# A transformer block with a mixture of experts on eight cores: tokens turned on TensorE, gathers spaced, key weights loaded by halves of columns

## The chip, the cores and the metric

The kernel runs on all 8 cores of one Trainium2 chip. Each core works alone on its share; nothing passes between cores. The metric is the device time of the slowest core in microseconds (us). A core has five engines with queues of their own: TensorE (PE, matmuls; PEld is its weight load), VectorE (DVE), ScalarE (ACT), GpSimd (POOL) and SyncE (SP). SP and POOL also issue DMAs. Each queue works in order, so an instruction that waits holds up all that stand behind it on its engine. Transfers issued from SP run on the DMA queue q1, those issued from POOL (among them all that cast, and the indirect gathers) on q0.

## The reference

`x` is [4, 8192, 1024] in f32. Biases are zero and the layer-norm gains one in the data, but the kernel computes with them.

```python
xn = layernorm(x)
# attention with elu features, linear in the sequence
h = layernorm(xn) * g1 + b1
q, k, v = split(h @ qkv_w.T)                 # 16 heads of 64
q, k = elu(q) + 1, elu(k) + 1
kv = k.T @ v ; ksum = sum(k)                 # per head, over all 8192 tokens
attn = (q @ kv) / (q @ ksum + 1e-6)
y1 = xn + attn @ proj_w.T + proj_b
s = y1 + gelu(layernorm(y1) @ fc1.T + b) @ fc2.T + b     # hidden 4096
# mixture of experts on xn: 2 shared experts, 2 of 16 routed
shared = (silu(xn @ wg_s) * (xn @ wu_s)) @ wd_s
w, idx = top2(softmax(xn @ router_w)), normalised
routed = sum over the two of w * (silu(xn @ wg_r[e]) * (xn @ wu_r[e])) @ wd_r[e]
out = x + s * silu(shared + routed)
```

## The kernel before

Core c takes batch c // 2 and owns one half of its sequence, 4096 tokens in 32 tiles of 128 (NO) or 8 groups of 512 (NG). Keys and values are computed for all 64 tiles (NT) of the batch, the other half's tiles only for kv. Weights and x come as f32 from HBM; matmuls run in bf16. The order of every engine's queue is written out by hand; `count` names the events and `w.wait_ge` waits for one. Results of matmuls rotate over five PSUM banks in the first stage (`UNITS`, `PLACE`, `free`): a unit may start once the unit five places before it has been read.

The stages in order, with their times on core 7:

1. Key weights and keys (0 to 100). SP loads the eight chunks of wk (`wf_at("k", k)`, L408 to L410), then x tiles 0 to 2 (three buffers xb), the router's weights, the chunks of wv and small constants; POOL loads the first group of transposed x (xt). VectorE and ScalarE cast the chunks in turn (L961, L1484). TensorE multiplies each cast chunk with replicated gains and biases (L552), `centre` (L975) then rewrites wk centred, half a row of columns (h) at a time, and products of tiles 0 to 3 follow (L613). VectorE's order (L1041 on) mixes centring with `stats`, `keys`, `features` and `norm`; `norm(t)` frees an x buffer, so SP loads x tile t + 3 behind it (L427).
2. Keys and values of tiles 4 to 63 (100 to 595). On tiles 44 to 59 the routing slots are made into a list of tokens: POOL writes two masks per slot half (`slot_low`, L1791, two operations each, 128 of them in all), VectorE one (`slot_high`), TensorE multiplies them (L691). On tiles 60 and 61 POOL makes the diagonals `diag(0)` and `diag(1)`, which a matmul of PE waits for, and loads wp.
3. Queries, attention and projection (595 to 861), in steps s. VectorE adds the residual (`residual`), ScalarE normalises (`norm2`, L1616), SP stores y1 and h2 to HBM (L446 to L457). There are three buffers of h2, so norm2 of tile i waits for the store of tile i - 3. POOL loads the shared experts' weights in steps 28, 44 and 60, and at step 67 issues token gather 0, weight gathers 0, 1, 2 and token gather 1 (L1874); weight gather 3 and token gathers 2 and 3 follow after the last step.
4. The routed stage (861 to 1543): RT = 79 steps j. A step is one tile of 128 routed tokens: `routed_gate_up`, `routed_down` of the step before, `turn_tokens` of the next (eight 128x128 transposes into bank 5, L839), and one or two shared units (`SHARED`: gate/up of group g, "gu", or down, "dn", sixteen matmuls each), with `turn_mid` between. POOL gathers the tokens' rows two steps ahead and the expert weights (1.5 MB in bf16) when a walk moves on to another expert, and loads parts of fc1. The shared units need xn turned: xnt, two buffers of one group. SP turns it by DMA transposes of 128 rows from HBM (`turn_x`, L438): the first eight between the stores of stage 3, the others, four at a time, when the last gate/up unit of group g has run (`after_unit`, L474). The same queue of SP stores the routed results (`store_y`, L460, two buffers yr) and the shared ones.
5. The dense layers (1543 to the end): fc1 with gelu and fc2, TensorE without gaps, and the sum of all parts.

In stage 4, buffers sgs, mrt and yr lie over y1 and h2 of stage 3, which is why ScalarE's first silu waits for the last stores of y1 and h2 (L1662 to L1664), and the first copies of mrt for those of h2 (L1424).

Of the kernel before, what the change touches and what calls it, by code (L numbers as in the profile page):

```python
# [117 lines left out]
UNITS = [("k_mean", 0, 0), ("k_bias", 0, 0), ("k_bias", 0, 1), ("k_mean", 0, 1)]  # L118
UNITS += [("k", t, 0) for t in range(4)]
# [68 lines left out]
def units_of(j):  # L188

    n = len(SHARED) - FIRST_UNITS  # L190
    return FIRST_UNITS + n * j // RT, FIRST_UNITS + n * (j + 1) // RT


def write_program(nc, count, stack, pb):
# [146 lines left out]
    wrb += [Mem(nc, yreg + 48 * KB, yreg + 64 * KB).alloc("wrb2", [128, 6144], BF16)]  # L341
    xg = [Zc.alloc(f"xg{i}", [128, D], BF16) for i in range(4)]
    wrb += [Zc.alloc("wrb3", [128, 6144], BF16)]
# [4 lines left out]
    mrt = [Zc.alloc(f"mrt{i}", [128, 256], BF16) for i in range(2)]  # L348
    yr = [Zc.alloc(f"yr{i}", [128, D], BF16) for i in range(2)]
# [51 lines left out]
    def sync(e):  # L401
# [6 lines left out]
        for k in range(8):  # L408
            e.dma_start(out=wf_at("k", k), in_=wkT[k * 128:(k + 1) * 128, :]).then_inc(
                *count(f"wk_load{k}", "wk_loaded", k, by=16))  # L410
# [5 lines left out]
        for t in range(3):  # L416
            load_x(t)
# [48 lines left out]
        def after_unit(u):  # L466
# [22 lines left out]

        for j in range(RT):  # L490
# [49 lines left out]
    def tensor(t):  # L540
# [11 lines left out]
        for k in range(8):  # L552
            w.wait_ge("wk_cast", k)
            for h in range(2):
                rhs = wk.ap()[:, k * D + h * 512:k * D + h * 512 + 512]
                t.matmul(pb[3 * h][:, :], grep.ap()[:, k * 128:(k + 1) * 128], rhs,
                         start=k == 0, stop=k == 7).then_inc(*count("pe", "mean", "k", k, h))
                t.matmul(pb[1 + h][:, :], brep.ap()[:, k * 128:(k + 1) * 128], rhs,
                         start=k == 0, stop=k == 7).then_inc(*count("pe", "bias", "k", k, h))
        for h in range(2):  # L560
            count.same(("unit", "k_mean", 0, h), ("mean", "k", 7, h))
            count.same(("unit", "k_bias", 0, h), ("bias", "k", 7, h))

# [49 lines left out]
        for tile in range(4):  # L613
            product("k", tile, 0)
        for tile in range(2):
# [218 lines left out]

        def shared_unit(n):
            kind, g, q = SHARED[n]
            (gate_up if kind == "gu" else down)(n, g, q)

# [1208 lines left out]
```

## Time and profile before

| | us |
|---|---|
| median of 3 runs | 2445.44 (2442.46 to 2461.25) |
| the profiled execution | 2441.35 |
| its span, slowest core (7) | 2439.8 |
| its fastest core (0) | 2387.8 |
| TensorE busy (core 7) | 2249.9 (92%) |
| VectorE, ScalarE, POOL busy | 1055.7, 836.2, 634.4 |

The span runs from the first to the last instruction of a core; the execution's time is that of the slowest core and a little around it. A busy share is an average over five stages with different limits. A wait is told as "engine, tile, line <- the engine, tile, line that ended it". SPq, POOLq and so on are the engines' issuing queues; "to landing" is the time from a DMA's issue until all of its data have arrived. In the chain of waits each piece is what the end waited for at that moment.

### The profile page before, as it was taken

The page shows a single profiled execution, that of the slowest core. Times are in us where ns is not written, and L with a number is a line of the kernel's source. Part 1 is how long each engine was busy: PE and PEld are TensorE (multiplying, and loading weights), DVE is VectorE, ACT ScalarE, POOL GpSimd, SP SyncE. Part 2 cuts the span into 40 slices and gives each one's busy share as a digit, 9 for nine tenths or more (in the row PEclk, how much of TensorE's full clock was granted, in tenths as well). Part 3 has the DMA queues.
Part 4 walks back from the last instruction along what each step waited for, and adds up shares of the span by engine and source line. Part 5 has one row for each costly group of instructions (what it writes and reads, how often), then busy time and mean ns, then how long its engine had stood idle before and what let it go on. Part 6 is the DMA issues. An engine that isn't in the chain of part 4 may idle for free.

```text
span 2439.8 us, 33621 instructions; the slowest of 8 cores (2387.8 to 2439.8 us)
## 1 busy us (share of the span) xinstructions
PE 2249.9 (92%) x11607; PEld 1057.1 (43%) x11607; DVE 1055.7 (43%) x1729; ACT 836.2 (34%) x1357; POOL 634.4 (26%) x612
## 2 busy tenths in 40 slices
PE   4899999898799949919999999999999999999998
PEld 1355544444344424404444444444444444444443
DVE  4667778665898812202222222132415041322414
ACT  1343433333688723303333333313131222213130
POOL 2003322775444213202222222111202021111202
PEclk9999999999899979959999999999999999999999
DMA  8485554344487476996786764931413132231412
GB/s 211 116 177 132 141 109 92 82 96 70 74 137 157 123 158 140 132 78 143 170 164 151 169 131 118 203 107 53 138 45 128 35 121 69 87 104 52 129 44 86
DMA packets 189301, 284.99 MB, mean 117 GB/s; under 512 B 88080, under 2 KB 113040, under 8 KB 186832
## 3 DMA queue, kind: packets, MB, share of 16 engines
q0 software_dynamic: 59648, 118.54, 28.1%
q1 hardware_dynamic: 129488, 164.31, 23.5%
q8 instruction: 96, 1.57, 0.3%
q14 instruction: 69, 0.57, 0.1%
HBM read 467.84 MB, written 71.04 MB: 221 GB/s over the span
## 4 chain that ended last, share of the span: by engine, by line
PE 82%; DVE 4%; DMA 4%; SPq 4%; POOL 2%; issue 2%; ACT 1%; DVEq 0%; POOLq 0%; ACTq 0%
PE pb L915 18%; PE pb L933 18%; PE pb L581 14%; PE pb L813 8%; PE pb L862 5%; PE pb L725 4%; PE pb L827 4%; PE pb L769 4%; SPq L440 4%; PE pb L881 3%; PE pb L850 1%; DMA y_d<-y 1%; DMA wkf<-wkT 1%; PE pb L603 1%; POOL ohl L1799 1%
## 5 line engine op out<-in xcount | busy, mean ns | idle before, releaser
L915 PE MATMUL pb<-h2t,fc 128*128 128x512 bf16 x2048 | 445.0, 380 | 3.8 <-DVE h2t L1437 3.8
L933 PE MATMUL pb<-fc,ge 128*128 128x512 bf16 x2048 | 443.3, 379 | 0.0
L915 PEld LDWEIGHTS pb<-h2t,fc 128*128 128x128 bf16 x2048 | 200.8, 98 | 246.8 <-issue 6.4
L933 PEld LDWEIGHTS pb<-fc,ge 128*128 128x128 bf16 x2048 | 200.4, 98 | 241.6
L1717 ACT ACTIVATE ge<-pb,f1c 128x512 bf16<-128x512 f32 x256 | 176.0, 688 | 294.4 <-PE pb L915 294.4
L581 PE MATMUL pb<-wk,xt 128*128 128x512 bf16 x1024 | 236.4, 383 | 7.1 <-DVE kp L1018 4.9
L581 PE MATMUL pb<-wv,xt 128*128 128x512 bf16 x1024 | 235.1, 381 | 3.3 <-DVE wv L982 3.0
L1946 POOL TENSOR_TENSOR tt<-tt,y1d 128x1024 f32<-128x1024 f32 x32 | 67.9, 2121 | 521.1 <-DVE tt L1463 521.1
L1457 DVE SCALAR_TENSOR_TENSOR th<-th,acc 128x1024 f32<-128x1024 f32 x32 | 39.2, 1224 | 377.5 <-ACT th L1728 377.5
L1859 POOL DMA_INDIRECT wrb<-wr,widx x79 | 78.7, 997 | 442.0 <-PE pb L850 427.0
L1728 ACT ACTIVATE th<-acc 128x1024 f32<-128x1024 f32 x32 | 33.7, 1054 | 374.1 <-DVE acc L1449 374.1
L862 PE MATMUL pb<-wrb,xgt 128*128 128x512 bf16 x632 | 151.0, 382 | 2.3 <-DMA wrb<-wr,widx 2.3
L813 PE MATMUL pb<-xnt,wgsb 128*128 128x512 bf16 x512 | 122.4, 382 | 32.5 <-DVE mids L1392 32.5
L1505 ACT ACTIVATE ke<-kp,col 128x512 bf16<-128x512 f32 x128 | 91.9, 722 | 173.5 <-DVE kp L1018 173.4
L581 PEld LDWEIGHTS pb<-wk,xt 128*128 128x128 bf16 x1024 | 97.6, 98 | 123.6 <-issue 16.9
L1018 DVE SCALAR_TENSOR_TENSOR kp<-pb,ss,kb 128x512 f32<-128x512 f32 x128 | 95.2, 749 | 124.7 <-PE pb L581 121.3
L581 PEld LDWEIGHTS pb<-wv,xt 128*128 128x128 bf16 x1024 | 97.9, 98 | 113.4 <-issue 9.2
L1392 DVE TENSOR_TENSOR mids<-pb,sgs 128x512 bf16<-128x512 f32 x64 | 44.2, 692 | 231.9 <-PE pb L871 166.3
L1922 POOL DMA_INDIRECT r<-yr_d,slot x64 | 70.1, 1095 | 224.4 <-DVE acc L1449 200.3
L725 PE MATMUL pb<-xt,wq 128*128 128x512 bf16 x512 | 123.6, 386 | 1.0 <-ACT vb L1525 1.0
L769 PE MATMUL pb<-P,fq 128*128 128x512 bf16 x512 | 119.8, 379 | 2.3 <-DVE fq L1337 2.3
L813 PE MATMUL pb<-xnt,wusb 128*128 128x512 bf16 x512 | 120.9, 379 | 0.0
(192 smaller groups left out, 2773.7 us busy)
## 6 DMA issues: line engine op xcount, KB each, us to landing
xb<-x SPq DMA_DIRECT2D x64, 512.0 KB, 4.3
xt<-xT POOLq DMA_DIRECT2D x24, 1024.0 KB, 11.7
yr_d<-yr SPq DMA_DIRECT2D x79, 256.0 KB, 2.7
xo<-x SPq DMA_DIRECT2D x32, 512.0 KB, 3.4
out<-xo SPq DMA_DIRECT2D x32, 512.0 KB, 2.6
xn_d<-xn SPq DMA_DIRECT2D x32, 256.0 KB, 2.6
y_d<-y SPq DMA_DIRECT2D x32, 256.0 KB, 4.1
h_d<-h SPq DMA_DIRECT2D x32, 256.0 KB, 5.5
```

Source lines behind the costliest of these rows:

```text
L440: e.dma_start_transpose(out=_t3(xnt[g % 2].ap(), 512)[:, :, q * 128:(q + 1) * 128], in_=xn_d[t0:t0 + 128, :]).then_inc(*count(f"xnt_load{g ...
L581: last = t.matmul(bank[:, :], xt[g % 2].ap()[:, k * 512 + q * 128:k * 512 + q * 128 + 128], weights.ap()[:, k * D + h * 512:k * D + h * 51 ...
L725: last = t.matmul(pb[n % 3][:, :], wq.ap()[:, k * D + c * 128:k * D + c * 128 + 128], xt[g % 3].ap()[:, k * 512:(k + 1) * 512], start=k == ...
L769: last = t.matmul(pb[5 + m % 3][:, :], fq[g % 3].ap()[:, c * 512 + q * 128:c * 512 + q * 128 + 128], P.ap()[:, c * D + h * 512:c * D + h * ...
L813: last = t.matmul(pb[pair + b][:, :], weights.ap()[:, k * D + m * 128:k * D + m * 128 + 128], xnt[g % 2].ap()[:, k * 512:(k + 1) * 512], s ...
L827: last = t.matmul(pb[pair + h][:, :], mid_at(g, k)[:, q * 128:q * 128 + 128], wdsb.ap()[:, k * D + h * 512:k * D + h * 512 + 512], start=k ...
L862: last = t.matmul(pb[4][:, :], xgt[j % 2].ap()[:, c * 128:(c + 1) * 128], wrb[BUF[j]].ap()[:, c * 512:(c + 1) * 512], start=c == 0, stop=c ...
L915: last = t.matmul(pb[m % 4][:, :], fc1.ap()[:, c * HID + o * 128:c * HID + o * 128 + 128], h2t.ap()[:, c * 512:(c + 1) * 512], start=c == ...
L933: last = t.matmul(pb[4 + 2 * (i % 2) + h][:, :], ge.ap()[:, k * 512 + q * 128:k * 512 + q * 128 + 128], fc2.ap()[:, k * D + h * 512:k * D ...
L1018: v.scalar_tensor_tensor(kp[n % 3].ap(), pb[PLACE["k", t, h] % 5][:, :], s_of(t, 1), kb1.ap()[:, h * 512:(h + 1) * 512], op0=ALU.mult, op1 ...
L1505: s.activation(ke[n % 3].ap(), kp[n % 3].ap(), AF.Exp, bias=c_of(C_NEG1)).then_inc(*count("act", "exp_k", n))
L1717: s.activation(ge.ap()[:, o * 512:(o + 1) * 512], pb[o % 4][:, :], AF.Gelu, bias=f1c.ap()[:, o:o + 1]).then_inc(*count("act", "gelu", 32 * ...
```

## The change

- *Tokens turned on TensorE.* For groups 2 to 7, SP loads rows of xn (plain 256 KB loads into two buffers xr) and TensorE turns each 128-row tile by eight transposes (`turn_rows`), ahead of a step's first shared unit and in the bank pair of the unit that follows; VectorE copies the bank to xnt (`turned_rows`). `ROWS_AT` says at which steps: 24 of them, two steps apart within a group, from step 5 to 62. The 24 DMA transposes of `after_unit` go; the first eight (groups 0 and 1) stay.
- *Gathers spaced.* At step 67 token gather 0 and weight gather 0 are issued, at step 71 token and weight gather 1; weight gathers 2 and 3 follow after the last step, then wds (before: step 60), then the loop, with the tokens of step j + 2 ahead of the weights of step j.
- *Memory and waits.* wrb3 moves behind the small buffers, so sgs and mrt lie over neither y1 nor h2. The first silu and the first mrt copies wait for no store; weight gather 3 waits for the last four y1 and last three h2 stores, and so, for h2, do the first two copies to yr.
- *Masks.* Half of the POOL masks (L1799) are written by VectorE. wp is loaded ahead of `diag(1)`.
- *Key weights by halves.* wk is loaded as 16 transfers of 128 x 512 instead of 8 of 128 x 1024, all of half 0, x tiles 0 and 1, half 1, x tile 2. Casts, mean and bias products and centring go by halves, the second half's behind the first tiles' products of the first half.

```diff
-UNITS = [("k_mean", 0, 0), ("k_bias", 0, 0), ("k_bias", 0, 1), ("k_mean", 0, 1)]
-UNITS += [("k", t, 0) for t in range(4)]
+UNITS = [("k_mean", 0, 0), ("k_bias", 0, 0), ("k", 0, 0), ("k", 1, 0), ("k", 2, 0)]
+UNITS += [("k_mean", 0, 1), ("k_bias", 0, 1), ("k", 3, 0)]
...
+ROWS_AT = {step_of(("gu", g - 2, 7)) + 1 + 2 * q: 4 * g + q for g in range(2, NG) for q in range(4)}
...
-    wrb += [Mem(nc, yreg + 48 * KB, yreg + 64 * KB).alloc("wrb2", [128, 6144], BF16)]
+    Yc = Mem(nc, yreg + 48 * KB, yreg + 64 * KB)
+    wrb += [Yc.alloc("wrb2", [128, 6144], BF16)]
+    xr = [Yc.alloc(f"xr{i}", [128, D], BF16) for i in range(2)]
...
+        def load_wk(h):
+            for k in range(8):
+                e.dma_start(out=wf_at("k", k)[:, h * 512:(h + 1) * 512],
+                            in_=wkT[k * 128:(k + 1) * 128, h * 512:(h + 1) * 512]).then_inc(
...
-        for t in range(3):
-            load_x(t)
+        load_x(0)
+        load_x(1)
+        load_wk(1)
+        load_x(2)
...
-            elif q == 7 and g + 2 < NG:
-                w.wait_ge("gu", g, 7)
-                w.wait_ge("xn_stored", (g + 2) // 2 * 8 + 7)
-                for p in range(4):
-                    turn_x(g + 2, p)
...
+        def load_rows(n):
+            if n >= 2:
+                w.wait_ge("rows_turned", n - 2)
+            elif n == 0:
+                w.wait_ge("q", NG * 8 - 1)
+                for k in range(4):
+                    w.wait_ge("xn_stored", 8 * k + 7)
+            i = ROWS[n]
+            e.dma_start(out=xr[n % 2].ap(), in_=xn_d[i * 128:(i + 1) * 128, :]).then_inc(
+                *count(f"xr_load{n % 2}", "rows", n, by=16))
...
             if j >= 2:
                 store_y(j - 2)
+            if j >= 1 and j - 1 in ROWS_AT:
+                n = ROWS.index(ROWS_AT[j - 1]) + 2
+                if n < len(ROWS):
+                    load_rows(n)
...
-        for tile in range(4):
+        for tile in range(3):
             product("k", tile, 0)
+        key_means(1)
+        product("k", 3, 0)
...
+        def turn_rows(n, u):
+            wait_shared_read(w, u - 1)
+            w.wait_ge("rows", n)
+            bank = pb[2 * ((u + 1) % 2)].bitcast(BF16)
+            for c in range(8):
+                last = t.transpose(bank[:, c * 128:(c + 1) * 128], xr[n % 2].ap()[:, c * 128:(c + 1) * 128],
+                                   identb.ap())
...
+            if j in ROWS_AT:
+                turn_rows(ROWS.index(ROWS_AT[j]), a)
             shared_unit(a)
...
         centre("k", 0)
-        centre("k", 1)
         stats(0)
+        cast_keys(1)
         keys(0, 0)
         stats(1)
         features(0, 0)
+        centre("k", 1)
         norm(0)
...
+            v.tensor_scalar(ohl[n % 8].ap()[:, 128:256], iotab.ap(),
+                            small((S, E2)[n % 2])[:, i:i + 1], c_of(C_PCOL), op0=ALU.is_equal,
+                            op1=ALU.mult).then_inc(*count("dve"))
...
+        def turned_rows(n, u):
+            g, q = ROWS[n] // 4, ROWS[n] % 4
+            w.wait_ge("rows_turned", n)
+            w.wait_ge("gu", g - 2, 7)
+            v.tensor_copy(_t3(xnt[g % 2].ap(), 512)[:, :, q * 128:(q + 1) * 128],
+                          _t3(pb[2 * ((u + 1) % 2)].bitcast(BF16)[:, :], 128)).then_inc(
...
                 else:
                     w.wait_own()
-                    w.wait_ge("y1_stored", NO - 1)
-                    w.wait_ge("y1_stored", NO - 2)
-                    w.wait_ge("h2_stored", NO - 4)
                 s.activation(sgs[n % 2].ap(), pb[pair][:, :], AF.Silu).then_inc(
...
             elif j == 3:
-                w.wait_ge("y1_stored", NO - 4)
-                w.wait_ge("h2", NO - 4)
+                for k in range(4):
+                    w.wait_ge("y1_stored", NO - 1 - k)
+                for k in range(3):
+                    w.wait_ge("h2_stored", NO - 1 - k)
...
             if s == 67:
                 gather_tokens(0)
                 gather_weights(0)
+            if s == 71:
+                gather_tokens(1)
                 gather_weights(1)
-                gather_weights(2)
-                gather_tokens(1)
...
+        gather_weights(2)
         gather_weights(3)
+        w.wait_ge("y1", 47)
+        g.dma_start(out=_t3(wdsb.ap(), D), in_=_rows(wds)).then_inc(
+            *count("wd_load", "wd_loaded", by=16))
         for j in range(RT):
+            if j + 2 < RT:
+                gather_tokens(j + 2)
             if j >= 4:
                 gather_weights(j)
-            if j + 2 < RT:
-                gather_tokens(j + 2)
```

## Rows read from the trace of the kernel before

**Rows 1.** Spans by core: us from first to last instruction, mean TensorE clock

```profile
core 2: 2400.7 us, clock 0.975
...
core 4: 2434.4 us, clock 0.970
```

**Rows 2.** Waits of PE, whole span, core 7: us in total, times, longest us

```profile
PE pb L871 <- ACT xgt L1681: 57.6, 2, 55.4
PE pb L813 <- DVE mids L1392: 32.5, 1, 32.5
...
PE pb L691 <- POOL ohl L1799: 11.9, 9, 2.2
```

**Rows 3.** Waits of PE from 860 to 1550, core 4

```profile
PE pb L871 <- ACT xgt L1681: 21.1, 2, 18.4
PE pb L862 <- DMA wrb<-wr,widx: 19.1, 5, 5.1
```

**Rows 4.** Waits of PE from 860 to 1550, core 2

```profile
PE pb L862 <- DMA wrb<-wr,widx: 9.3, 3, 3.5
```

**Rows 5.** Chain of waits from 1000 to 1110, core 7: start us, us, what

```profile
1036.65 38.45 SPq L440
...
1083.26 5.08 DMA yr_d<-yr
...
1088.91 1.03 ACT xgt L1681
...
1090.44 3.41 PE pb L862 x8
...
1099.61 1.73 PE pb L862 x8
...
1102.20 0.45 PE pb L850 x8
...
1108.80 0.45 PE pb L850 x8
```

**Rows 6.** Timeline of ScalarE near 890: start us, us, instruction, idle before it

```profile
884.67 1.24 ACT L1621 ACTIVATE h<-y,mv 128x1024 bf16<-128x1024 bf16 x1 [12.87 <-DMA h_d<-h]
898.44 1.28 ACT L1665 ACT_TABLE_LOAD   x1 [12.53 <-DMA y_d<-y]
```

**Rows 7.** Timeline of PE from 900 to 915, core 7

```profile
901.34 3.36 PE L813 MATMUL pb<-xnt,wgsb 128*128 128x512 bf16 x8 [32.48 <-DVE mids L1392]
...
914.59 0.61 PE L850 MATMUL pb<-identb,xg 128*128 128x128 bf16 x8
```

**Rows 8.** Single lines: duration ns min/median/max, first and last start us

```profile
L1799 POOL TENSOR_SCALAR ohl<-iotab,rsm,col x64: 775/785/1812, 431.5 to 563.7; 128x128 bf16<-128x128 bf16 x64
...
L956 DVE TENSOR_SCALAR grep<-onesb,g1c x8: 249/250/254, 8.0 to 10.2; 128x128 bf16<-128x128 bf16 x8
...
L850 PE MATMUL pb<-identb,xg x632: 219/219/297, 868.2 to 1524.7; 128*128 128x128 bf16 x158
```

**Rows 9.** DMA issues: count, KB, us to landing; first two from 849.65, 853.47

```profile
wrb<-wr,widx POOLq DMA_INDIRECT x1, 12.9
...
xg<-xn_d,gidx POOLq DMA_INDIRECT x1, 30.9
...
xn_d<-xn SPq DMA_DIRECT2D x32, 256.0 KB, 2.6
...
wdsb<-wds POOLq DMA_DIRECT2D x1, 2048.0 KB, 16.6
...
pjb<-pjb POOLq DMA_DIRECT2D x1, 256.0 KB, 22.3
```

**Rows 10.** Timeline of VectorE at the start, core 7

```profile
29.92 0.69 DVE L963 CAST wk<-wkf 128x1024 bf16<-128x1024 f32 x1 [8.06 <-DMA wkf<-wkT]
...
35.02 0.69 DVE L963 CAST wk<-wkf 128x1024 bf16<-128x1024 f32 x1 [1.84 <-DMA wkf<-wkT]
...
66.92 1.29 DVE L993 BATCH_NORM_STATS2 bst<-xb 128x6 f32<-128x512 f32 x2 [3.64 <-DMA xb<-x]
```

More of the change, by code:

```diff
@@ L191, in units_of, with step_of @@
     return FIRST_UNITS + n * j // RT, FIRST_UNITS + n * (j + 1) // RT
+def step_of(unit):
+    n = SHARED.index(unit)
+    return next(j for j in range(RT) if units_of(j)[0] <= n < units_of(j)[1])
+ROWS_AT = {step_of(("gu", g - 2, 7)) + 1 + 2 * q: 4 * g + q for g in range(2, NG) for q in range(4)}
+ROWS = sorted(ROWS_AT.values())
+assert all(step_of(("gu", g - 2, 7)) + 7 < step_of(("gu", g, 0)) for g in range(2, NG))
 def write_program(nc, count, stack, pb):
@@ L407, in sync @@
         count.same(("small",), ("small", 3))
-        for k in range(8):
-            e.dma_start(out=wf_at("k", k), in_=wkT[k * 128:(k + 1) * 128, :]).then_inc(
-                *count(f"wk_load{k}", "wk_loaded", k, by=16))
+        def load_wk(h):
+            for k in range(8):
+                e.dma_start(out=wf_at("k", k)[:, h * 512:(h + 1) * 512],
+                            in_=wkT[k * 128:(k + 1) * 128, h * 512:(h + 1) * 512]).then_inc(
+                    *count(f"wk_load{k}_{h}", "wk_loaded", k, h, by=16))
+        load_wk(0)
         def load_x(t):
@@ L975, in centre @@
         def centre(kind, h):
-            weights, bank = (wk, pb[3 * h]) if kind == "k" else (wv, pb[5 + h])
+            weights, bank = (wk, pb[PLACE["k_mean", 0, h] % 5]) if kind == "k" else (wv, pb[5 + h])
             w.wait_ge("mean", kind, 7, h)
@@ L1422, in vector @@
                 w.wait_ge("routed_down", j - 2, 1)
-            else:
-                for k in range(4):
-                    w.wait_ge("h2_stored", NO - 1 - k)
             v.tensor_copy(mrt[j % 2].ap(), pb[5].bitcast(BF16)[:, 0:256]).then_inc(
@@ L1687, in routed_out @@
                 w.wait_ge("y_stored", j - 2)
+            else:
+                for k in range(3):
+                    w.wait_ge("h2_stored", NO - 1 - k)
             s.activation(yr[j % 2].ap()[:, 0:512], pb[6][:, :], AF.Copy).then_inc(
@@ L1827, in gpsimd @@
             if t == SBC_AT[1]:
-                diag(1)
                 w.wait_ge("ids", 63)
@@ L1831, in gpsimd @@
                     *count("wp_load", "wp_loaded", by=16))
+                diag(1)
                 for k in range(8):
@@ L1856, in gather_weights @@
             elif j == 3:
-                w.wait_ge("y1_stored", NO - 4)
-                w.wait_ge("h2", NO - 4)
+                for k in range(4):
+                    w.wait_ge("y1_stored", NO - 1 - k)
+                for k in range(3):
+                    w.wait_ge("h2_stored", NO - 1 - k)
             g.indirect_dma_start(
```

68 lines of the change are left out of this document (43 added, 25 removed).

## The prediction

> **What bounds the kernel now.** I read the spans by core first. The cores run the same program on different halves of batches and end up to 52 us apart, and the slowest sets the time. On core 4 the span is 2434.4, on core 2 it is 2400.7 [rows 1]; the page is core 7's, 2439.8. Outside the span lie 2441.35 - 2439.8 = 1.55 us. Everything below is summed against this execution, which is 4.1 us under the median of the runs, 2445.44; I leave that distance out, because it is of the size of the stalls that differ from core to core.
>
> The page has TensorE busy for 92% of the span, so what can be won is its idle 8%, some 190 us. The waits of PE on core 7 [rows 2] name three that the change touches: 57.6 us for the turned tokens (xgt), 32.5 us for the first shared units' results (mids), 11.9 us for the slot masks (ohl). The same view on core 4 and core 2 shows the first of them to be a matter of luck: 21.1 us on core 4 [rows 3], absent on core 2, where only waits for gathered weights are left [rows 4].
>
> The chain of waits explains the first [rows 5]. SyncE's queue issues the DMA transposes of line 440; one issue of the four that follow one another there takes 38.45 us alone. Behind it in the same queue stand the stores of the routed results (yr_d), whose landing 5.08 us later lets ScalarE copy the next yr, turn to xgt and release PE. The cause is therefore a blocked queue, not the transposed data, which would be needed much later.
>
> The second wait: ScalarE is in order. It does the last norm2 at 884.67, after 12.87 us of waiting for a store of h2, and then waits 12.53 us more for the last store of y1 before its first silu at 898.44 [rows 6]; PE goes on at 901.34 [rows 7].
>
> **The change part by part.**
>
> *Transposes on TensorE.* The 24 DMA transposes of groups 2 to 7 go; 24 plain row loads on SP, 24 x 8 = 192 PE transposes and 24 VectorE copies come. A token tile of eight such transposes costs PE 0.45 us in the chain [rows 5], so 24 x 0.45 = +10.8 us on the path. Bounds: below, 10 us if part of it falls into remaining waits; above, each transpose standing alone at 0.219 us [rows 8], 192 x 0.219 = 42 us. I take 10.8, since the row with eight in a run is the same form. The copies: ScalarE's copy of the same 128x1024 bank takes 1.03 us [rows 5]; VectorE is idle for most of this stage, and the next user of the bank comes a whole unit later (sixteen matmuls, 3.5 us at the 1.73 of eight), so they cost PE nothing. If that cover went, they would cost 24 x 1.03 = 25 us. The wait ahead of each turn is for the unit before, whose result was read while PE did the routed matmuls. The row loads are issued two rows ahead; rows stand two steps apart, a step is 6.6 us (1108.80 - 1102.20) [rows 5], so about three steps, 20 us, lie between issue and need.
> What it removes: on core 7 57.6 us, on core 4 21.1, on core 2 nothing; after such a stall eight matmuls took 3.41 instead of 1.73 [rows 5], 1.7 us more to regain.
> A rule speaks against this edit. The Trainium skill, "TensorE: Matmul & The Clock Gate", section "Part 4: PE-mode transpose", has about 275 ns for one in a kernel; that estimate would make it 192 x 0.275 = 53 us and the total 42 us worse than mine. The trace disagrees: eight take 0.45 us.
>
> *Slot masks.* Half of POOL's mask operations (64 of L1799, 0.785 us each) move to VectorE, where one of this form and shape takes 0.25 [rows 8]. Per token tile POOL loses 4 x 0.785 = 3.1 us and VectorE gains 4 x 0.25 = 1.0 ahead of the features that release POOL; net 2.1 us earlier, against waits of at most 2.2 us [rows 2]. Gain between 0 and 11.9 us; I take 10, nearly all, because the longest wait is the net's size. Loading wp ahead of the second diagonal (diag) puts one POOL issue in front of a matmul that waits for it; I keep the 1.9 us not taken for that.
>
> *Start of the routed stage.* The buffers of the first silus no longer lie over y1 and h2, so the 12.53 us wait [rows 6] goes and PE restarts near 901.3 - 12.5 = 888.8; the same waits now stand before the fourth weights gather and the first two yr copies. But ScalarE's norm2 stays in front, and what gates it stays too: the h2 store starves while weight gathers run. Spacing them doesn't end that: gather 0 is issued at the same time and lands after 12.9 us [rows 9], gather 1 follows before it has landed, gather 2 behind norm2 of tile 30, still before gather 1 is through. What is late next is tokens 2. Before, they went out right behind weights 3. Now POOL's queue has: weights 2, weights 3 (waiting for every y1 and h2 store), the whole of wds, then tokens 2. The queue serves in order: tokens 1, issued right behind three weight gathers, landed after 30.9 us, and pjb, 256 KB right behind wq's 2 MB, after 22.3, where a store of that size takes 2.6 [rows 9]. So: last norm2 884.67 + 1.24 [rows 6], its store 2.6, weights 3 out at 888.5; 12.9 for it, 16.6 for wds less some 2 of landing that overlaps [rows 9], 1 for the tokens (an estimate, an eighth of wds is 2): about 917. PE comes to turn_tokens(2) 914.59 - 901.34 = 13.3 us after its restart [rows 7], now near 902, and waits; before, it got there at 914.59. The stall moves: +2 us on core 7. Bounds: all 12.5 us won; 4.4 lost, at 919, if nothing overlaps. I take +1.
>
> *Key weights by halves.* Half of the bytes have landed when the fourth whole chunk could be cast, 29.92, and all at 35.02 [rows 10]: the first centring starts 5 us earlier. Then the second half's casts, means and centring stand between the same VectorE operations, so what of the 5 us reaches the first norm, whose x buffer is loaded again behind it, lies anywhere from 0 to 5. VectorE already waited 3.64 us for just that x tile at 66.92 on core 7 [rows 10], behind DMA queues whose bytes are the same, so most of a gain ends in a longer wait there. The number of DMAs doubles: four whole chunks took 35.02 - 29.92 = 5.1 us, 1.27 each; if a half counted as a whole, the first half would land no earlier and the second 10 us later, about 5 of which the work on the first would cover. Bounds: 5 won, 5 lost. I take 1.5 won, nearer the wait than the free gain.
>
> *Tokens ahead of weights per step, memory moves:* nothing; the order frees the tokens by one POOL issue.
>
> **The sum.** Common to all cores: +10.8 - 10 - 1.5 + 1 = +0.3. Core 7: 2439.8 - 57.6 - 1.7 + 0.3 = 2380.8. Core 4: 2434.4 - 21.1 - 1.7 + 0.3 = 2411.9; some 4 us of its weight waits (19.1) [rows 3] fall next to the transposes, so 2408. Core 2: 2400.7 + 0.3 = 2401. The slowest core decides. I take 2404, between core 2, which has nothing left to guess, and core 4; with 1.55 outside the span, 2405 us, 1.7% under the median.
>
> **The rivals.**
> *Forecast:* the blocked queue goes, the other edits cancel: 2405, between 2395 and 2413. Chance 0.50.
> *The start closes too:* wds does not hold tokens 2 up, or the stores land in the gap between gathers. For it: with only two weight gathers queued at first the stores could slip through. Against it: the rows of the queue in order. All cores gain 12.5 more, 2392 (2378 to 2395). Chance 0.20.
> *A stall stays:* the yr stores starve behind weight gathers and fc1 loads even without transposes, on one unlucky core. For it: a 256 KB tile took 30.9 us behind gathers [rows 9]; against it: core 2 had none [rows 4]. 10 to 25 us more, 2413 to 2430. Chance 0.20.
> *Other side, rows late:* the row loads land late, and now PE itself waits in its own queue. A load as slow as the 30.9 us [rows 9] against 20 us of lead costs 10.9; at all 24 it is 262 us, over 2600. It decides from an average of 40 / 24 = 1.7 us late per row, which turns the gain of 40 into nothing. For it: the load shares DMA engines with the gathers; against it: it moves where the slower transposes were. Chance 0.05.
> *The change doesn't do what it says:* turning on PE costs what each such matmul takes alone, 42 [rows 8] instead of 10.8 us: 2405 + 31 = 2436. Chance 0.05. The Trainium skill's figure on the same page, an estimate, would land near there (2447).
>
> **How the numbers follow.** About 1% is what a measurement of this kernel can tell from no change: 2421 and 2470 are the borders. Faster holds the forecast, the start closing, and a little over half of the third: 0.82. Same holds the rest of the third and the last: 0.14. Slower: 0.04. The range 2382 to 2428 leaves out the last two cases, the tail of the third and the lowest of the second: 0.2.
>
> **What would show it.** No DMA_TRANSPOSE on SP between 900 and 1500 and no PE wait for xgt above 6 us; PE time between a row's first transpose and the unit's first matmul near 0.45; no ohl wait; PE restarting near 889 and then waiting some 15 us for tokens 2 (wait for xg, DMA), the wds load having landed just before; the first centring some 5 us earlier, but the x tile's wait longer and the steady stage beginning at most 3 us earlier. Wrong would be: PE waiting for the rows, a stall that stays behind yr_d, or no wait for tokens 2.

## The result, and the profile after

The changed kernel takes 2417.61 us (median of 3 runs, 2411.48 to 2419.84); the kernel before took 2445.44. The ratio is 0.9894 [0.9844, 0.9943], a gain of 1.1%. Measured again beside later kernels, on another chip, it was 0.9849 [0.9798, 0.99]. A ratio here is a time over that of the kernel before, both run in turn on one chip, with a 95% interval; executions in which the cores of one die ran longer at a lower clock are left out of it. The forecast was 2405.

The spans by core (compare [rows 1]):

```profile
core: us from the first to the last instruction, mean granted TensorE clock
core 0: 2394.5 us, clock 0.980
core 1: 2410.3 us, clock 0.977
core 2: 2401.8 us, clock 0.975
...
core 4: 2418.3 us, clock 0.978
...
core 7: 2387.3 us, clock 0.978
```

Core 7, the slowest before, is now the fastest; it lost 52.5 us. Core 2 stayed where it was. The slowest is core 4. The waits of its TensorE (engine, line, what was waited for: us in total, times, longest) answer to [rows 2, 3]:

```profile
PE pb L916 <- DMA wrb<-wr,widx: 24.6, 9, 6.7
PE pb L852 <- DVE mids L1460: 20.3, 1, 20.3
PE pb L904 <- DMA xg<-xn_d,gidx: 14.0, 1, 14.0
PE pb L738 <- POOL dg L1846: 5.4, 2, 2.7
...
PE pb L925 <- ACT xgt L1763: 0.3, 1, 0.3
...
PE pb L730 <- POOL ohl L1882: 0.3, 1, 0.3
```

The wait for turned tokens (xgt) is gone, here and on every core (at most 2.2 us, on core 6), and so is the one for the masks (ohl). New is one wait of 14.0 us for gathered tokens, xg (12.5 to 16.8 on the other cores). The wait for the first shared units' results (mids) stays, with 20.3 us where core 4 had 36.2. The rest is told best by stages. The table is worked out from the starts of the first matmul of a kind in the trace of each core (the rank product of `ranks`, the first query product, shared unit, down unit and fc1 product), in us:

| stretch | mean of 8 cores, before | after | core 4, before | after | core 7, before | after |
|---|---|---|---|---|---|---|
| start to rank product | 372.1 | 377.0 | 369.2 | 377.8 | 372.9 | 369.6 |
| to first query product | 225.2 | 209.8 | 227.7 | 207.3 | 222.2 | 211.5 |
| to first shared unit | 265.6 | 264.3 | 263.0 | 266.1 | 266.2 | 266.2 |
| to first down unit | 91.8 | 97.1 | 94.0 | 95.3 | 90.2 | 95.9 |
| to fc1 | 557.1 | 555.0 | 582.3 | 573.7 | 591.2 | 545.7 |
| to the end | 897.7 | 897.9 | 898.2 | 898.1 | 897.1 | 898.4 |

Before, the slowest core was made by 57.6 us of luck in the fifth row. After, that is gone, and common gains and losses remain: 15 won at the masks, 5 lost at the first stage, 5 lost at the start of the routed stage. These are one execution of each kernel: measured again, the changed kernel's rank product starts at a mean of 372.0, and core 4 is at 2408.7.

One row's turn, from TensorE's timeline of core 4 (start, duration, line, operation, count):

```profile
1048.71 0.61 PE L904 MATMUL pb<-identb,xg 128*128 128x128 bf16 x8
1049.16 0.61 PE L888 MATMUL pb<-identb,xr 128*128 128x128 bf16 x8
1049.61 3.62 PE L866 MATMUL pb<-wdsb,mids 128*128 128x512 bf16 x16
```

The eight transposes of L888 take 1049.61 - 1049.16 = 0.45 us, as taken from [rows 5], and nothing waits around them.

### The profile page after: what moved, and what is told of

Same layout as the page of the kernel before. It is cut to its first block, busy times and chain, and to the rows that moved or that the text cites. A ratio compares the mean times of both kernels' runs of the same rounds, so it can differ in the third digit from the quotient of the medians.

```text
span 2418.3 us, 34111 instructions; the slowest of 8 cores (2387.3 to 2418.3 us)
## 1 busy us (share of the span) xinstructions
PE 2268.7 (94%) x11799; PEld 1068.6 (44%) x11799; DVE 1089.0 (45%) x1821; ACT 837.5 (35%) x1361; POOL 581.4 (24%) x548
## 3 DMA queue, kind: packets, MB, share of 16 engines
q0 software_dynamic: 59648, 118.54, 27.9%
## 4 chain that ended last, share of the span: by engine, by line
PE 82%; DMA 10%; DVE 5%; issue 2%; ACT 1%; POOL 1%; SPq 0%; DVEq 0%; POOLq 0%; ACTq 0%
PE pb L971 18%; PE pb L989 18%; PE pb L618 14%; PE pb L852 7%; PE pb L916 5%; DMA wrb<-wr,widx 5%; PE pb L764 4%; PE pb L808 4%; PE pb L866 4%; PE pb L935 3%; DMA xt<-xT 1%; DMA h_d<-h 1%; PE pb L904 1%; DMA xg<-xn_d,gidx 1%; PE pb L640 1%
## 5 line engine op out<-in xcount | busy, mean ns | idle before, releaser
L618 PE MATMUL pb<-wk,xt 128*128 128x512 bf16 x1024 | 240.2, 387 | 15.7 <-DVE kp L1082 10.2
L916 PE MATMUL pb<-wrb,xgt 128*128 128x512 bf16 x632 | 155.6, 391 | 24.6 <-DMA wrb<-wr,widx 24.6
L1928 POOL DMA_INDIRECT xg<-xn_d,gidx x79 | 79.8, 1011 | 316.1 <-PE pb L904 199.6
L1589 ACT ACTIVATE ke<-kp,col 128x512 bf16<-128x512 f32 x128 | 91.8, 722 | 151.5 <-DVE kp L1082 151.4
L852 PE MATMUL pb<-xnt,wgsb 128*128 128x512 bf16 x512 | 124.1, 386 | 20.3 <-DVE mids L1460 20.3
```

Source lines behind the costliest of these rows:

```text
L618: last = t.matmul(bank[:, :], xt[g % 2].ap()[:, k * 512 + q * 128:k * 512 + q * 128 + 128], weights.ap()[:, k * D + h * 512:k * D + h * 51 ...
L852: last = t.matmul(pb[pair + b][:, :], weights.ap()[:, k * D + m * 128:k * D + m * 128 + 128], xnt[g % 2].ap()[:, k * 512:(k + 1) * 512], s ...
L916: last = t.matmul(pb[4][:, :], xgt[j % 2].ap()[:, c * 128:(c + 1) * 128], wrb[BUF[j]].ap()[:, c * 512:(c + 1) * 512], start=c == 0, stop=c ...
L1589: s.activation(ke[n % 3].ap(), kp[n % 3].ap(), AF.Exp, bias=c_of(C_NEG1)).then_inc(*count("act", "exp_k", n))
L1928: g.indirect_dma_start(out=xg[j % 4].ap(), out_offset=None, in_=xn_d, in_offset=bass.IndirectOffsetOnAxis(ap=gidx.ap()[:, TILE[j]:TILE[j] ...
```

## The experiments

Theory at this point: the blocked queue is gone as forecast. Three things separate 2405 from 2417.6: the halves of the key weights lose instead of winning, the routed stage starts with a stall that the order of DMAs on GpSimd's queue makes, and core 4 waits for weights because its gathers come in bursts together with fc1's loads. The rivals: the difference is chance between executions, or the gain at the masks only gives back what the first stage lost.

**The key weights in whole chunks again (k1), and halves alone on the kernel before (k2).**

```diff
-UNITS = [("k_mean", 0, 0), ("k_bias", 0, 0), ("k", 0, 0), ("k", 1, 0), ("k", 2, 0)]
-UNITS += [("k_mean", 0, 1), ("k_bias", 0, 1), ("k", 3, 0)]
+UNITS = [("k_mean", 0, 0), ("k_bias", 0, 0), ("k_bias", 0, 1), ("k_mean", 0, 1)]
+UNITS += [("k", t, 0) for t in range(4)]
...
-        load_x(0)
-        load_x(1)
-        load_wk(1)
-        load_x(2)
+        for t in range(3):
+            load_x(t)
```

k2 is the same edit the other way, put on the kernel before.

> The changed kernel with the key weights again in whole chunks; everything else as changed. Theory: the halves cost about 5 us, because the load of x tile 3, issued earlier, still lands only behind the small constants in the same queue, and VectorE's order puts it ahead of the value centring. Then the first rank product starts about 5 us earlier on the average core (372 instead of 377 us) and the time is near 2412. Rival, the forecast's own term: halves save 1.5, so 2419. Rival 2: what is lost at the start is found again in stage 2 where another engine sets the pace, so 2417 to 2418.

> The kernel before with the key weights by halves and nothing else. Theory: about 5 us slower than before (2450), rank products near 377 us, VectorE waiting 7 us for x tile 3. The forecast's term: 1.5 us faster (2444). If stage 2 takes the loss up (its mask products wait for GpSimd and so have slack ahead), the loss at the first query product is smaller than at the rank product.

Measured: k1 0.9909 [0.9856, 0.9962], which can't be told from the changed kernel; k2 1.0023 [0.9995, 1.005]. The rank product of k1 starts at a mean of 370.6, so in this pair of executions the halves cost 6.4 us; in k2 it starts at 372.3, where the kernel before has 372.1, so here they cost nothing, where the expectation had 5 us. One execution is not enough: the same first stage differs by up to 5 us between executions (see below, where all are put together). k2 also shows the luck in the stall for xgt: with the DMA transposes still there, core 7 waits 12.0 us for it in k2 and core 1 27.9, where the kernel before had 57.6 and 24.6. VectorE's waits in the first 100 us show where halves lose. On core 4 of the changed kernel:

```profile
DVE wk L1021 <- DMA wkf<-wkT: 15.8, 4, 6.6
DVE bst L1057 <- DMA xb<-x: 7.5, 1, 7.5
```

and on core 4 of the kernel before:

```profile
DVE wk L963 <- DMA wkf<-wkT: 21.1, 4, 7.7
```

The casts wait 5.3 us less, and x tile 3 takes it all: 7.5 us, where the kernel before has 2.0 for all x tiles of the span together.

**The small constants behind x tile 6 (k3).** In both kernels x tile 3 landed 1 to 2 us after f1c, the last of eight small constants ahead of it in SyncE's queue (on core 4 of the changed kernel at 50.2 + 15.6 = 65.8, f1c at 44.0 + 19.9 = 63.9).

```diff
-        for i, (dst, src) in enumerate([(row, d_row), ... (f1c, d_f1b)]):
-            e.dma_start(out=dst.ap(), in_=src).then_inc(*count("rest", "rest", i, by=16))
...
             load_x(t + 3)
+            if t == 3:
+                for i, (dst, src) in enumerate([(row, d_row), ... (f1c, d_f1b)]):
+                    e.dma_start(out=dst.ap(), in_=src).then_inc(*count("rest", "rest", i, by=16))
...
```

> The changed kernel with the eight loads of small constants (row to f1c) issued behind x tile 6 instead of ahead of x tile 3. Theory: x tile 3 landed 2 us behind f1c in both kernels, so the constants ahead of it in SyncE's queue are what it waits for; its wait on VectorE (7.5 us on core 4) goes under 1 us, the zeroing products start near 79 instead of 84 to 87 us, and the time is 2410 to 2413. Rival: the 4 MB of value weights and the second group of transposed x hold x tile 3 back anyway; then the wait stays above 4 us and the time at 2416 to 2418.

Measured: 0.9888 [0.9852, 0.9925], not to be told from the changed kernel. The wait did not go under 1 us: 4.79 on core 4, 1.06 on core 0, and all waits of VectorE for x tiles together fell from 10.2 us to 5.5 on the mean of the cores (3.2 before the change). The zeroing products (the products with zeros behind the first tiles) start at a mean of 81.6, not 79. So the constants are about half of the cause; that the value weights and transposed x make the other half, as the rival had it, was not tried by itself. The products for the means of the query weights, some 100 us later and in the same place of all kernels, start at these means of the cores: whole chunks 182.5, 180.9, 181.3 (kernel before, k1, k7); halves 187.4, 183.6, 182.5, 184.4, 184.3, 185.1, 182.4 (the changed kernel, k4, k2, k5, k6, k8, the changed kernel again); halves with the constants late 180.2, 182.4, 182.2 (k3, b1, b3); whole chunks with the constants late 183.1 (b2, two of whose cores lost 6.3 and 6.8 us in one wait for transposed x). Halves cost 184.2 - 181.6 = 2.6 us, with executions 5 us apart. The three with the constants late have a mean of 181.6, but b1 and the changed kernel beside it both lie at 182.4, so that moving the constants gives time back is not shown.

Of the 2.6 us, 1.6 are there when the zeroing products start (84.7 against 83.1); the rest comes later. On core 4 of the changed kernel, between 84 and 189 us, it is one wait of TensorE, which core 4 of the kernel before does not have:

```profile
PE pb L618 <- DMA xt<-xT: 3.9, 1, 3.9
```

The sixteen matmuls right behind it take 5.03 us instead of 3.61. On the mean of the cores this wait for transposed x is 2.0 us in the changed kernel, 0.4 to 1.6 in the other six executions with halves, 0.1 to 0.8 in the three with whole chunks. What lengthens it was not tried.

**Both masks on GpSimd again (k5).**

```diff
-            v.tensor_scalar(ohl[n % 8].ap()[:, 128:256], iotab.ap(), small((S, E2)[n % 2])[:, i:i + 1],
-                            c_of(C_PCOL), op0=ALU.is_equal, op1=ALU.mult).then_inc(*count("dve"))
...
-                            op1=ALU.mult).then_inc(*count("pool", "slot_low", n))
+                            op1=ALU.mult).then_inc(*count("pool"))
+            g.tensor_scalar(ohl[n % 8].ap()[:, 128:256], iotab.ap(), a, c_of(C_PCOL),
+                            op0=ALU.is_equal, op1=ALU.mult).then_inc(*count("pool", "slot_low", n))
```

> The changed kernel with both slot masks on GpSimd again (wp still ahead of the second diagonal). Theory: the move of the masks is worth the whole 15 us by which the stage from the rank product to the first query product got shorter (225 to 210 on the mean of the cores): 12 us of waits for ohl, and 3 us because each mask product that takes eight matmuls took 0.43 to 0.52 us instead of 0.28 even where no wait is listed. So that stage is back at 225, the ohl waits at 11 to 12 us, and the time 12 to 15 us above the changed kernel's. Rival, the forecast's size: 10 us. Rival 2: the gain of that stage is the lateness of its start, then it stays at 210.

Measured: 1.0006 [0.9975, 1.0036]; all that the change had won is gone. The stage from the rank to the first query product takes 228.4 us on the mean, 18.6 more than changed and more than the 12 to 15 expected, and TensorE on core 4 waits for the masks again:

```profile
PE pb L730 <- POOL ohl L1881: 12.4, 8, 2.3
```

The waits are 12, the effect is over 15. Windows over exactly this stage show the remainder: the first is core 4 before, the second core 4 after (columns: length, busy time and count by engine, granted clock, DMA share, GB/s).

```profile
369.20:596.90 227.70, 203.72 (x1135) 98.34 (x1134) 140.72 (x287) 78.44 (x148) 135.82 (x158) 0.96 0.44 84
```

```profile
377.80:585.10 207.30, 192.74 (x1135) 95.12 (x1134) 154.18 (x351) 78.58 (x148) 81.97 (x95) 1.00 0.48 92
```

The same 1135 matmuls kept PE busy 11.0 us less, at a granted clock of 1.00 instead of 0.96. A wait of 2.17 us for a mask is followed at once by slow products (core 4 before):

```profile
462.20 0.23 PE L691 MATMUL pb<-ohh,ohl 128*128 128x80 bf16 x2 [2.17 <-POOL ohl L1799]
462.27 5.30 PE L581 MATMUL pb<-wk,xt 128*128 128x512 bf16 x16
467.41 0.63 PE L603 MATMUL pb<-vb,fk 128*128 128x129 bf16 x8
467.88 3.61 PE L581 MATMUL pb<-wv,xt 128*128 128x512 bf16 x16
```

Sixteen products took 5.30 us instead of 3.61. So a mask that is 2.2 us late costs 3.9.

**Tokens 2 ahead of wds (k4).**

```diff
         gather_weights(3)
+        gather_tokens(2)
         w.wait_ge("y1", 47)
         g.dma_start(out=_t3(wdsb.ap(), D), in_=_rows(wds)).then_inc(
...
-            if j + 2 < RT:
+            if 0 < j < RT - 2:
                 gather_tokens(j + 2)
```

> The changed kernel with token gather 2 issued ahead of the load of wds. Theory: TensorE's wait for tokens 2 (12.5 to 16.8 us on every core) is a wait behind the 2 MB of wds in GpSimd's queue; it goes to under 2 us, the fourth weights and wds come in time, and the time falls by about 12 us to 2405. Rival: the stall moves on, to the weights of step 3 (wrb) or to the first down unit, which needs wds; then 2413 to 2418.

Measured: 0.9895 [0.985, 0.994], not to be told from the changed kernel; the stage from the first shared to the first down unit takes 90.5 instead of 97.1 on the mean. Not 12 but 6.6 us came, because the next tokens, still behind wds, take the place of tokens 2 (core 4, TensorE):

```profile
889.84 0.61 PE L904 MATMUL pb<-identb,xg 128*128 128x128 bf16 x8 [2.01 <-DMA xg<-xn_d,gidx]
...
905.44 1.01 PE L904 MATMUL pb<-identb,xg 128*128 128x128 bf16 x8 [8.84 <-DMA xg<-xn_d,gidx]
```

So it is wds that the tokens stand behind; the expectation missed that tokens 3 stand behind it as well.

**The start of the routed stage in another order (k6).** The wait in front of this, 20.3 us for mids, is ScalarE's last norm2 waiting for a store of h2. On core 4 of the changed kernel (ScalarE, then GpSimd's queue):

```profile
853.70 1.24 ACT L1706 ACTIVATE h<-y,mv 128x1024 bf16<-128x1024 bf16 x1 [3.21 <-DMA h_d<-h]
...
874.79 1.24 ACT L1706 ACTIVATE h<-y,mv 128x1024 bf16<-128x1024 bf16 x1 [19.37 <-DMA h_d<-h]
876.11 1.28 ACT L1747 ACT_TABLE_LOAD   x1
```

```profile
845.75 1.01 POOL L1944 DMA_INDIRECT wrb<-wr,widx  x1 [0.31 <-issue]
...
856.23 1.04 POOL L1944 DMA_INDIRECT wrb<-wr,widx  x1 [0.37 <-issue]
879.46 1.00 POOL L1944 DMA_INDIRECT wrb<-wr,widx  x1 [22.20 <-DMA h_d<-h]
880.47 0.96 POOL L1981 DMA_DIRECT2D wdsb<-wds  x1
881.73 1.06 POOL L1928 DMA_INDIRECT xg<-xn_d,gidx  x1 [0.30 <-issue]
```

Weight gathers 1 (845.75) and 2 (856.23) run while the store is out, and weight gather 3 with all that stands behind it waits for the same store. k6 puts wds back to step 60 and gather 1 behind the last norm2:

```diff
                 gather_tokens(1)
-                gather_weights(1)
...
+            if s == 60:
+                w.wait_ge("y1", 47)
+                g.dma_start(out=_t3(wdsb.ap(), D), in_=_rows(wds)).then_inc(
+                    *count("wd_load", "wd_loaded", by=16))
+        w.wait_ge("h2", NO - 1)
+        gather_weights(1)
+        gather_tokens(2)
         gather_weights(2)
+        gather_tokens(3)
         gather_weights(3)
-        w.wait_ge("y1", 47)
-        g.dma_start(out=_t3(wdsb.ap(), D), in_=_rows(wds)).then_inc(
-            *count("wd_load", "wd_loaded", by=16))
         for j in range(RT):
-            if j + 2 < RT:
+            if 2 <= j < RT - 2:
                 gather_tokens(j + 2)
```

> The changed kernel with the loads ahead of the routed stage in another order: wds at step 60 again, weight gather 1 only behind the last norm2, tokens 2 and 3 each ahead of weight gathers 2 and 3. Theory: the store of h2 that the last norm2 waits for (22 us to landing on core 4) starves behind weight gathers 1 and 2, not behind gather 0; so TensorE's wait for mids falls from 20 to under 5 us, the wait for tokens 2 goes, and in their place come waits for gathered weights of steps 2 and 3, some 12 us, as each gather takes 13 us and a step 6.6. The stage from the first shared unit to the first down unit falls from 97 to about 77, the time by about 20 us to 2385 to 2398. Rival: gather 0 alone starves the store too, or the weights that come later cost TensorE as much as the wait that goes; then the stage stays at 90 or more and the time above 2400.

Measured: 0.9798 [0.9734, 0.9862]. The stage from the first shared to the first down unit takes 72.7 instead of 97.1 us on the mean. On core 4 a store of h2 issued at 851.4 lands after 2.2 us; the one issued at 855.0 in the changed kernel took 22.4. With gather 0 alone under way the store does not starve, so the rival falls. The wait for xg is gone, that for mids is 1.8 us, and in their place stand three short waits for weights (core 4, TensorE):

```profile
854.30 1.89 PE L852 MATMUL pb<-xnt,wgsb 128*128 128x512 bf16 x8 [1.76 <-DVE mids L1460]
867.11 2.84 PE L916 MATMUL pb<-wrb,xgt 128*128 128x512 bf16 x8 [3.46 <-DMA wrb<-wr,widx]
878.36 3.45 PE L916 MATMUL pb<-wrb,xgt 128*128 128x512 bf16 x8 [2.79 <-DMA wrb<-wr,widx]
888.40 1.89 PE L916 MATMUL pb<-wrb,xgt 128*128 128x512 bf16 x8 [1.73 <-DMA wrb<-wr,widx]
```

Over the whole routed stage core 4 waits 30.6 us for weights, 6.0 more than in the changed kernel. k6 moves wds, the tokens and gather 1 at once; what each is worth by itself is shown only for the tokens (k4).

**The turning alone, on the kernel before (k7).** The edit is `turn_rows`, `turned_rows`, `load_rows` and the two buffers xr of the diff above, and nothing else.

> The kernel before with the rows turned on TensorE and nothing else. Theory: the stalls for xgt (57.6, 24.6 and 21.1 us on three cores) go on all cores, none over 6 us is left, and each core pays 10.8 us for the turns; the slowest is then core 4 with 2434.4 - 21.1 - 1.7 + 10.8 = 2422, or another within 5 us. Rival: stores of yr starve behind gathers without any transpose; then xgt stalls of 10 us and more remain and the time is 2430 or more. Rival 2: a turn costs more than 0.45 us in place; then the shortest core's routed stage grows by 20 us and more.

Measured: 0.9933 [0.9879, 0.9987]. No wait for xgt over 2.7 us in total is left on any core, so the blocked queue was the DMA transposes alone; the rival of starving yr stores falls. From the first shared unit to fc1 the five cores with at most 6 us of that stall before (0, 2, 3, 5, 6) grew by 16.9, 11.6, 7.1, 2.5 and 7.5 us, 9.1 on the mean. Of this 2.1 are a longer wait for mids (core 0: 38.5 us instead of 23.7), which the turns don't make; with the 2.7 us of xgt stall that they lost on the mean this leaves 9.7 for the turns, where 10.8 were forecast, with single cores between 7 and 13. Core 4 had 2412.9 and not the 2422 expected: its wait for mids fell to 19.7 us in this execution. Cores 1 and 6 became the slowest with 2422.0, the expected number by chance, and their slowness is not a wait: see the last section.

**fc1 out of the steps (k8).** All sixteen loads of fc1 stand behind the last step.

```diff
-            if j in FC1_AT:
+        for j in FC1_AT:
                 c, h = FC1_AT[j] // 2, FC1_AT[j] % 2
```

> The changed kernel with all sixteen loads of fc1 behind the last step instead of one every four steps. It is for the routed stage alone: the dense layers then wait for fc1, 25 to 60 us. Theory: the waits for gathered weights come in runs of steps in which several walks change their expert, 1.5 MB each, and the 512 KB of fc1 among them only add to that; on core 4 the 24.6 us fall to some 12 to 18. Rival: fc1 is what holds the gathers up; then they fall under 6.

Measured in one execution: core 4 waits 14.3 us for weights instead of 24.6, and its stage from the first down unit to fc1 takes 560.5 instead of 573.7.

```profile
PE pb L971 <- DMA fc<-fc1T: 39.1, 6, 8.4
...
PE pb L916 <- DMA wrb<-wr,widx: 14.3, 5, 5.6
```

In five other executions with fc1's loads and the weight gathers in the places of the changed kernel (k1, k3, k4, k5 and the changed kernel again) core 4 waited 18.4 to 21.8 us and took 565 to 571 us for the stage, so by this one execution fc1's share is 4 to 10 us of the waits and 5 to 13 of the stage; the rest stays without fc1 among the gathers. The mean of the cores gains 1.5 to 5 us (551.0 against 552.5 to 555.9): it is mostly core 4's matter.

**The combinations (b1, b2, b3), with the changed kernel beside them.** b1 is k6 and k3; b2 is b1 with whole key chunks; b3 is b1 with fc1's loads moved:

```diff
-FC1_AT = {8 + 4 * n: n for n in range(12)}
-FC1_AT.update({SHORT_END + 3 + 4 * n: 12 + n for n in range(4)})
+FC1_AT = {j: n for n, j in enumerate([6, 7, 9, 10, 12, 13, 20, 22, 24, 26, 28, 30])}
+FC1_AT.update({j: 12 + n for n, j in enumerate([57, 59, 73, 75])})
```

> The changed kernel once more, beside the combinations and on the same chip, as their measure. It should lie at 0.985 to 0.994 of the kernel before. Its rank product starts at a mean of 374 to 377 us, its stage from the rank product to the first query product takes 210, that from the first shared to the first down unit 97.

> The reordered start of the routed stage together with the small constants loaded behind x tile 6. Theory: both gains add, 24 us at the routed stage's start and 3 to 5 at the first stage, so the rank product starts near 371, the first down unit comes 73 us after the first shared one, and the time is 24 to 29 us under the changed kernel's. Rival: the start of the first stage differs by 3 us from one execution to the next anyway, and the constants' place is worth nothing; then the rank product stays at 374 or later, and the time 20 to 24 us under.

> The same with the key weights in whole chunks. Theory: halves cost some 3 us (rank product at a mean of 374.2 us over three kernels with halves, 371.4 over two with whole chunks), so this one is 2 to 4 us ahead at the rank product and in the time. Rival: halves lose only because x tile 3 lands behind the constants; with these out of the way halves win 2 to 5 us at the rank product, and this one is slower.

> The combination with halves, and the sixteen loads of fc1 at steps 6 to 13, 20 to 30, 57, 59, 73 and 75 instead of every fourth step, away from most steps at which TensorE waited for gathered weights (16 to 18, 35, 50 to 55, 58 to 72). Theory: with fc1 out of the stage core 4 was 10 to 13 us shorter in it; two thirds of that come back, so the waits for weights on core 4 fall from 24 to 31 to under 20 and its stage from the first down unit to fc1 from 572 to about 564. Rival: the loads in a row hold up token gathers, or those at 73 and 75 are late for fc1; then no gain, and new waits for xg or fc.

Measured on one chip: the changed kernel 0.9849 [0.9798, 0.99], b1 0.9745 [0.9708, 0.9783], b2 0.9748 [0.97, 0.9796], b3 0.9718 [0.9677, 0.9759]. b1 gains what k6 gains at the routed stage (71.5 us to the first down unit; 94.7 in the changed kernel beside it); its rank product starts at 372.0, as the changed kernel's does in this measure (374 to 377 was expected of that), so for the first stage the rival holds. Whether halves or whole chunks are better with the constants out of the way stays open: b1 and b2 are equal, and the profiled execution of b2 had cores 6 and 7 at a granted clock of 0.81 from 190 to 290 us. b3 can't be told from b1 by its ratio, but its executions took 2377.2 to 2379.0 where b1's took 2379.8 to 2388.8, and in the profiled ones the slowest core came down from 2382.8 to 2376.8:

```profile
core 3: 2376.8 us, clock 0.982
core 4: 2369.6 us, clock 0.986
```

Core 4 waits 19.8 us for weights instead of 29.7 and reaches fc1 559.9 us after its first down unit instead of 564.1; core 3 pays for it, with 28.4 us of such waits instead of 15.2. The loads were moved, not removed, and bursts fall into other steps on other cores. The eight cores now end within 9.5 us of one another.

## Why the prediction was right or wrong

The time, 2417.6, lies in the range 2382 to 2428, but not in the forecast's own stretch (2395 to 2413): it lies where the rival "a stall stays" was put (2413 to 2430). That rival's mechanism, stores of yr that starve without transposes, did not come. What moved the time there are the terms below.

*The blocked queue* was right on place and size. Between 900 and 1500 us SyncE issues no DMA transpose of tokens, only one of h2 (h2t) for fc1; no core waits over 2.2 us for xgt; a turn takes 0.45 us; the rows load in 4.2 us and TensorE never waits for one. Core 7 needs 45.5 us less from its first down unit to fc1; the forecast was -57.6 - 1.7 + 10.8 = -48.5. The rivals of late rows and of turns at 42 us did not come. The Trainium skill, "TensorE: Matmul & The Clock Gate", section "Part 4: PE-mode transpose", has about 275 ns for a transpose in one kernel. For eight in a run that does not hold here: they take 0.45 us together.

*Core 4's waits for weights*: here a step failed. Of them "some 4 us" were to go with the transposes, and they grew from 19.1 [rows 3] to 24.6. In the six executions with the weight gathers and fc1's loads in the places of the changed kernel they were 18.4 to 24.6; k2, with the transposes, has 20.6. So they do not come from the transposes; by 4 to 10 us they come from fc1 (k8). Core 4 gained 8.6 us from the first down unit to fc1, where 21.1 + 1.7 + 4 - 10.8 = 16.0 were forecast; in the other five executions of those six it gained 10.9 to 17.1.

*The slot masks* were right in direction and undersized: -10 forecast with 11.9 as bound, -15.4 measured on the mean, -20.4 on core 4. The bound counted the waits [rows 2] and not the slow products that follow them (1.7 us behind the wait shown, 11.0 us of busy time in the stage on core 4), though the same was counted for the xgt stall [rows 5]. A mask on VectorE takes 0.307 us, where 0.25 was forecast. wp ahead of the second diagonal cost what had been kept back for it: dg waits 5.4 us instead of 3.4.

*The start of the routed stage* was right on both waits and short in its sum. It was worked out for core 7 (TensorE):

```profile
847.30 1.89 PE L852 MATMUL pb<-xnt,wgsb 128*128 128x512 bf16 x8
...
874.16 3.29 PE L852 MATMUL pb<-xnt,wgsb 128*128 128x512 bf16 x8 [19.34 <-DVE mids L1460]
...
904.01 1.01 PE L904 MATMUL pb<-identb,xg 128*128 128x128 bf16 x8 [16.50 <-DMA xg<-xn_d,gidx]
904.81 3.35 PE L852 MATMUL pb<-xnt,wgsb 128*128 128x512 bf16 x8
908.00 1.89 PE L852 MATMUL pb<-xnt,wusb 128*128 128x512 bf16 x8
```

It goes on 874.2 - 847.3 = 26.9 us after its first shared unit; 888.8 - 861.3 = 27.5 was forecast. Tokens 2 let TensorE on 56.7 us after it; forecast 917 - 861.3 = 55.7. But +1 was taken for the stage, and it grew by 5.7 on core 7 and by 5.3 on the mean, more than the bound of 4.4. On core 7 tokens 2 are 56.7 - 53.3 = 3.4 us later than before (914.6 - 861.3 = 53.3 [rows 7]); the other 2.3 are what the sum left out behind the second wait, slow matmuls (908.00 - 904.01 = 3.99 us, where the same group takes 2.17 some steps later) and one turn of rows. That core 4 came out at +1.3 is luck: how long a core had waited for mids before differed, 36.2 us on core 4 and 23.7 on core 0. k4 and k6 show the two causes that the forecast named, wds ahead of the tokens and the store of h2 that starves. What the store starves on can be counted. While it was out, core 4's DMA engines moved this, by queue (packets, MB, share of the engines' time, 860 to 872 us):

```profile
q0 software_dynamic: 152, 1.67, 92.0%
q1 hardware_dynamic: 179, 0.32, 7.8%
```

Both queues moved about as many packets, but those of the gathers are 11 KB and those of the stores 1.8 KB. The Trainium skill, "DMA: Bandwidth & Descriptors", section "Queues, rings and completion order", says that each DMA engine takes turns between its queues packet by packet; the two counts agree with that.

*The key halves* came out with the other sign, as far as single executions show it: "I take 1.5 won" between 5 won and 5 lost. The first centring began 7.7 us earlier on core 4 (29.61 against 37.35), and the x tile's wait grew as said, but by more than the gain: a mean loss of 2.6 us over ten executions, which neither k1's nor k2's time shows. The step that failed is that only most of a gain "ends in a longer wait there"; all of it did, and about half of the wait goes with eight small constants in the same queue, which the working had left out. Of the 8.6 us that core 4 lost in the profiled execution 2.3 are there at the zeroing products; the rest is the wait for transposed x, 3.9 us, and slow matmuls behind it.

*The sum* for core 4, stage by stage: +8.6 (forecast -1.5), -20.4 (-10), +3.1 (0), +1.3 (+1), -8.6 (-16.0), -0.1; in all -16.1 where -26.5 was forecast. The 3.1 stands in a stage of which the change moves only the DMAs at its end; it took 263.0 us before, the least of the eight cores, and 266.1 after; most other cores and executions have 258 to 267, and the cause was not tried. Core 4, 2408 in the forecast, is the slowest 10 us later, and core 7 came to 2387.3 (forecast 2380.8). That core 2 has 2401.8 where 2401 was forecast is luck, as its masks gave 14.8 us and its routed stage took 17.5. So is core 4's 2408.7 when the changed kernel was measured again: the masks gave 18.7 there and the first stage lost 6.1. The executions that count for the ratios took 2405.6 to 2419.8 on the two chips, so some of the 12.6 us between 2405 and 2417.6 is the spread of executions.

## What to carry to other kernels

Before weighing a stall, ask which transfers stand ahead of its data in the same queue and which large ones run in another queue at the time: order and spacing of a handful of DMAs at the seam of two stages were worth more (24 us) than any change of arithmetic here. A short wait of TensorE cost its length and then slow matmuls (2.17 and 1.7 us for one mask here); add both. And where the slowest of eight cores sets the time, remove what falls on one core by chance first, then look at which core is next.

## What the runs showed of the hardware that was not expected

A core can work without a gap at a lower clock for a hundred us. Core 7 of b2 is busy 100.0 us of the hundred from 190 to 290 at a granted clock of 0.81. TensorE on core 6 of k7, 640 to 720 us, is busy 78.9 of 80 us at 0.81, while cores 4 and 5 of the same die, and core 2, have 1.00 there (core 6):

```profile
640.00:680.00 40.00, 39.19 (x147) 16.25 (x148) 29.02 (x46) 27.85 (x48) 12.27 (x14) 0.81 0.33 67
680.00:720.00 40.00, 39.74 (x147) 16.60 (x149) 28.52 (x46) 27.08 (x47) 15.94 (x19) 0.81 0.64 112
```

It did 147 matmuls in each 40 us, where core 2 did 181 and 185. Four cores of k7 (0, 1, 6 and 7) had this and took 276 to 283 us for the queries and attention, the other four 267 to 268; what lowers the clock there was not tried. The other surprise is the size of a small load: f1c, 16 KB, took 14.4 us to land before and 19.9 after on core 4, where an x tile of 512 KB has a median of 4.4, and in both kernels the x tile issued behind it landed 1 to 2 us after it.
